# Max tiles of four heads by one masked addition and one maximum, an earlier copy of u, and reordered row loads in an attention and feed-forward kernel

## The edit

Of the tiles on the diagonal, those with four heads are now masked by one addition in place, with the mask broadcast over the heads, and reduced by one maximum, in place of four instructions that each mask and reduce one head; their price is raised. ScalarE's copy of `u` comes ahead of the normalising activations of its slot. In the first batch SyncE issues the last maximum rows ahead of the second group's stack loads for the next batch, not behind them; in later batches the order stays.

```diff
-    price = [nh * (w + 110) if diagonal else nh * w + 110 for _, _, nh, _, w, diagonal in max_tiles]
+    price = [2 * (nh * w + 110) if diagonal and nh == GH else nh * (w + 110) if diagonal else nh * w + 110
+             for _, _, nh, _, w, diagonal in max_tiles]
+    NARROW = [n for n, tile in enumerate(max_tiles) if tile[2] == GH]
...
                 store_group(b, 1)
                 if not pre:
                     load_piece(0)
-                if pre:
-                    load_stacks(b + 1, 1)
                 if b == 0:
                     max_rows(b, 3)
                 if pre:
+                    load_stacks(b + 1, 1)
                     store_parts(b + 1, 1)
                 if b > 0:
                     max_rows(b, 3)
...
+                    if n > 0 and steps[n - 1][0] != qh:
+                        u_out(b, g, steps[n - 1][0])
+                    elif n == 0 and g > 0:
+                        u_out(b, g - 1, QH - 1)
                     if pre:
                         normalised(0, b + 1, slot)
                     if post:
                         normalised(1, b - 1, slot)
-                    if n > 0 and steps[n - 1][0] != qh:
-                        u_out(b, g, steps[n - 1][0])
-                    elif n == 0 and g > 0:
-                        u_out(b, g - 1, QH - 1)
...
-                if diagonal:
+                if diagonal and nh == GH:
+                    scores = bank[:, 0:nh * w].rearrange("p (h k) -> p h k", h=nh)
+                    nc.vector.tensor_tensor(scores, scores, mask_qk[:, NQ - w:NQ].rearrange("p (o k) -> p o k", o=1)
+                                            .broadcast_to([P, nh, w]), ALU.add).then_inc(s["narrow_masked"], 1)
+                    dve.wait_ge(s["narrow_masked"], (b * G + g - 1) * len(NARROW) + NARROW.index(n) + 1)
+                    last = nc.vector.tensor_reduce(dst, scores, AX, ALU.max)
+                elif diagonal:
```

More of the change, by code:

```diff
@@ L321, in build @@
                  "split_step parts_stored b1_loaded "
-                 "scratch_ready scalar_took vector_took max_scores max_taken m_final m_split_step m_loaded "
+                 "narrow_masked scratch_ready scalar_took vector_took max_scores max_taken m_final m_split_step m_loaded "
                  "scores exped probs_used u_taken sums_loaded inv_ready inv_stored inv_loaded "
```

## The computation

```python
h = _layernorm(x) * (1 + ca) + sa
c_q = h @ W_dq;  Q = (c_q @ W_uq).reshape(B, S, 16, 16)
c_kv = h @ W_dkv
K = (c_kv @ W_uk).reshape(B, S, 16, 16);  V = (c_kv @ W_uv).reshape(B, S, 16, 16)
scores = einsum('bqhd,bkhd->bhqk', Q, K) / sqrt(16)
attn = softmax(where(causal, scores, -inf), axis=-1)
x = x + ga * (einsum('bhqk,bkhd->bqhd', attn, V).reshape(B, S, 256) @ W_o)
h = _layernorm(x) * (1 + cb) + sb
x = x + gb * (einsum('gmo,gho->gmh', einsum('gmh,goh->gmo', h, W1) + b1, W2) + b2)
```

## Baseline

| what | value |
|---|---|
| time, median of 3 (lowest to highest) | 1372.61 us (1370.91 to 1373.33) |
| the profiled execution, time and span | 1374.35 us, 1372.6 us |
| TensorE busy, granted clock | 1299.2 us (95%), 0.978 |
| VectorE, ScalarE, GpSimd busy | 1016.5 (74%), 795.7 (58%), 357.3 us (26%) |
| masked maximum of 128, 256, 384, 512 columns, mean | 321, 451, 576, 704 ns |
| `w<-sm,w` addition of 512 columns by VectorE, mean | 692 ns |
| `qs<-mrow` from issue to landing: least, median, most | 1.8, 1.9, 6.8 us |

### Profiler output for the unedited kernel

One profiled execution on the slowest core, in us unless ns is written; L12 is line 12 of the kernel. 1 busy time (PEld: TensorE's weight loads), 2 busy tenths in 40 slices (PEclk: granted clock), 3 DMA queues, 4 the chain that ended last, 5 costly groups with the idle time before them and its releaser, 6 DMA issues.

```text
span 1372.6 us, 25020 instructions
## 1 busy us (share of the span) xinstructions
PE 1299.2 (95%) x8776; PEld 640.8 (47%) x8776; DVE 1016.5 (74%) x3141; ACT 795.7 (58%) x1170; POOL 357.3 (26%) x365
## 2 busy tenths in 40 slices
PE   6889989999999999999999999999899999999996
PEld 3234435444554445444554445544455444544455
DVE  4887777877777877867778777778678777868724
ACT  4147655757557576565566575475654656645760
POOL 1300710146001560026301370014600165010203
PEclk9679999999999999999999999999999999999999
DMA  4770596309652286605764087621966137551141
GB/s 124 154 128 32 102 162 137 99 25 166 155 122 62 70 153 144 131 32 117 147 155 111 14 141 170 140 65 54 164 128 137 47 87 151 118 112 33 19 126 44
DMA packets 100492, 146.80 MB, mean 107 GB/s; under 512 B 18067, under 2 KB 55635, under 8 KB 100367
## 3 DMA queue, kind: packets, MB, share of 16 engines
q1 hardware_dynamic: 100367, 145.20, 49.5%
HBM read 101.26 MB, written 34.62 MB: 99 GB/s over the span
## 4 chain that ended last, share of the span: by engine, by line
PE 69%; DVE 15%; ACT 5%; DMA 4%; issue 4%; SPq 2%; POOL 1%; ACTq 0%; DVEq 0%; POOLq 0%
PE sm L1345 15%; PE u L1378 15%; PE st L1362 12%; DVE sm L985 5%; PE sm L1314 4%; PE sm L1272 4%; DVE mx L989 4%; PE sm L1293 4%; PE sm L1319 4%; PE st L1360 3%; ACT xn L857 2%; PE sm L1261 2%; PE sm L1267 2%; ACT prob L880 2%; DVE stats L952 2%
## 5 line engine op out<-in xcount | busy, mean ns | idle before, releaser
L880 ACT ACTIVATE prob<-st 128x1024 f32<-128x1024 f32 (+3 forms) x768 | 583.4, 809 | 325.8 <-PE st L1362 322.3
L985 DVE CUSTOM_DVE_ANT_0 sm<-sm,mask_qk 128x128 f32<-128x128 f32 x992 | 465.7, 513 | 149.5 <-PE sm L1345 145.6
L1345 PE MATMUL sm<-ks,qs 96*128 96x512 bf16 (+3 forms) x1536 | 449.3, 335 | 10.2 <-DVE mx L985 6.2
L1362 PE MATMUL st<-qs,ks 99*128 99x512 bf16 (+3 forms) x1536 | 407.4, 328 | 1.3 <-ACT prob L880 1.1
L989 DVE TENSOR_REDUCE mx<-sm 128x1 f32<-128x512 f32 (+2 forms) x534 | 344.9, 683 | 49.6 <-PE sm L1345 47.3
L1378 PE MATMUL u<-prob,vs 128*32 128x512 f32 (+3 forms) x3072 | 327.2, 499 | 8.5 <-ACT us L868 8.1
L1345 PEld LDWEIGHTS sm<-ks,qs 96*128 96x128 bf16 x1536 | 140.7, 98 | 261.8 <-issue 72.3
L1360 PE MATMUL st<-mask_kq,ident_b 128*128 128x128 bf16 x1024 | 205.3, 221 | 17.2 <-DMA qs<-mrow 11.5
L1362 PEld LDWEIGHTS st<-qs,ks 99*128 99x128 bf16 x1536 | 149.5, 98 | 115.2 <-issue 15.9
L709 POOL TENSOR_TENSOR rstd<-var,half 128x8 f32<-128x8 f32 x14 | 23.0, 1642 | 561.8 <-DVE var L969 561.8
L985 DVE DVE_READ_ACCUMULATOR2_ANT mx<- 128x1 f32 x992 | 137.8, 139 | 0.1
(11 more groups left out here) (146 smaller groups left out, 1038.6 us busy)
## 6 DMA issues: line engine op xcount, KB each, us to landing
qs<-parts_scratch SPq DMA_DIRECT2D x186, 128.0 KB, 4.6
ks<-parts_scratch SPq DMA_DIRECT2D x186, 128.0 KB, 7.3
parts_scratch<-parts SPq DMA_DIRECT2D x30, 768.0 KB, 4.1
w<-L_ffn_W_dram SPq DMA_DIRECT2D x16, 1024.0 KB, 5.3
uc<-us SPq DMA_DIRECT2D x124, 64.0 KB, 2.4
xa<-L_attn_x_dram SPq DMA_DIRECT2D x7, 1024.0 KB, 5.6
w<-L_attn_x_dram SPq DMA_DIRECT2D x7, 1024.0 KB, 5.7
w<-inv_scratch SPq DMA_DIRECT2D x14, 512.0 KB
```

Source lines behind the costliest of these rows:

```text
L880: nc.scalar.activation(prob[:, n % 2, 2 * pair:2 * pair + 2, q0:NQ], st[:, pair, :, q0:NQ], ACT.Exp, scale=SCALE).then_inc(s["exped"], 1)
L985: last = nc.vector.tensor_tensor_reduce(out=scores, in0=scores, in1=mask_qk[:, NQ - w:NQ], scale=1.0, scalar=LOWEST, op0=ALU.add, op1=ALU. ...
L1345: last = mm(bank[:, j * w:(j + 1) * w], qs[0:ROWS, h, qb * P:(qb + 1) * P], ks[0:ROWS, h, k0:k0 + w], start=not masked, stop=True, skip_gr ...
L1362: last = mm(st[:, pair, j, q0:NQ], ks[:, h, kb * P:(kb + 1) * P], qs[:, h, qh * NQ + q0:(qh + 1) * NQ], start=not diagonal, stop=True, ski ...
```

## Timing with the edit

Change in run time: +1.6%.

The kernel became slower: 1395.57 us against 1372.97 us, medians of four runs each, a ratio of 1.0161 with a 95% interval of 1.0136 to 1.0187.

What follows compares the result with a forecast made beforehand. The prediction took TensorE, busy 95% of the span at a granted clock near full, to bound the kernel, so only its waits could be won. Sum: 1372.6 - 4.9 - 5 + 3, about 1365.7 us, range 1360 to 1372.

Steps and rivals of the forecast that it cites:

- The way to a slower kernel that the forecast named, 1381 us: Over half of VectorE's 25 us reaches TensorE through the three-bank ring, copy's gain given back: about 1381 us; slower 0.07.
- That VectorE's extra work would cost TensorE 3 us: 62 tiles of four heads: 1.4 us for 1.0, some 25 us more on VectorE; 3 us added for TensorE.
- That the changed prices would shift a few tiles, either way: Tiles among slots: the changed prices shift a few, either way; no size in the sum.
- That the low waits would show how much TensorE could lose: Ahead of the scores: TensorE's waits for masked maxima, 6.2 us, are small now, so 3 us is added.
- That rows sent ahead of the stack loads would save 4.9 us: First batch: last rows land in about 2 us, not 6.8, with the second stack load behind them; 4.9 us saved.
- That the earlier copy of u would save 5 us: Seven batches: copy before two normalising activations cuts each wait about 0.98 us; counted 0.7 us a batch, 5 us saved.

## Review

### Why the prediction was wrong

A gain of 6.9 us, to 1365.7 us, was forecast with 80% for faster; the kernel became 22.6 us slower. The main cause is the tile of four heads, by its instructions and by its price together. With both put back, and the earlier copy of u and the reordered rows kept, the kernel took 1372.77 us, 22.8 us less than the change. Part of this depends on the order of the rows: with the old order put back and the rest of the change kept, the kernel took 1386.19 us. Against the copy of u alone, that puts the tile of four heads at about 13 us in the old order (ratios to the kernel before of 1.0096 and 1.0004), and at 21 to 23 us in the new one. The way to a slower kernel that the forecast named, 1381 us, had over half of VectorE's extra work pass through the ring of banks to TensorE, and the copy's gain given back; it holds part of the mechanism, but neither the prices nor the load of b1.

**That VectorE's extra work would cost TensorE 3 us.** This term was mis-sized, and too small. The work itself was forecast well: some 25 us more, and VectorE's busy time rose by 22.4 us. One addition of 512 columns and one maximum take 1.33 us where four fused maxima of 128 columns followed each other every 0.25 us, 0.96 us in all. But 74% busy did not mean slack at the right moments. VectorE empties a ring of three banks in order, so a late tile delays every bank behind it. The new instructions alone, in the old slots, cost 6.2 us by the medians and 3 us by the ratios to the kernel before; in the profiles they lengthen each steady batch (the second to the seventh) by 0.9 us, 5.4 us in six.

The Trainium skill, in Perfetto Trace Analysis, Optimizing Scalar/DVE Operations, says that each VectorE instruction has a data-access overhead and that "Grouping and performing larger operations can improve throughput if the engine is saturated." This case's trace does not show a gain from it: the grouped form passes over the tile twice, 1.33 us, and the fused form once, 0.96 us, and the engine was not saturated.

**That the changed prices would shift a few tiles, either way.** This step failed most. The raised price changes which tiles stand in 27 of the 48 slots, and an extra tile in front of a side task can make that task wait for a bank. With the prices changed alone, so with the old maxima in the new slots, the kernel cost 8.9 us more than in the old slots (7.5 us by the ratios), and 1.2 us of it came in every steady batch apart from the slots that wait for rows. In that kernel slot 14 shows how: it received a tile worth 0.22 us of TensorE and grew by 0.59. Which tile stands ahead of which task was fixed by the list of prices and could have been counted ahead of the run; it was set to zero because its sign was unknown.

**That the low waits would show how much TensorE could lose.** The 6.2 us that was read ahead of the scores was one line of several; the side tasks waited too, their projections most, on this line of the kernel before:

```profile
PE sm L1272 <- DVE mx L985: 7.0, 13, 0.7
```

All of TensorE's waits for VectorE's maxima came to 21.0 us before and 31.3 us after, 5.4 us of it behind b1. More of the loss stands in no wait: the same 8776 matmuls show 14.6 us more of busy time. Some of that is time at a lower clock, but in a steady batch apart from the slots that wait for rows, where the granted clock stays full, the busy time rose from 149.3 to 150.9 us and the length from 153.3 to 155.0. A start that is late by less than the recorded length of the matmul ahead of it counts as busy. With the old maxima in the new slots, the start in slot 14 was 0.37 us late (0.59 - 0.22) and 0.20 us was marked as waiting.

The Trainium skill, in Perfetto Trace Analysis, Identifying the Most-Contended Engine, warns that the busy share of matmuls is no good measure of the distance to the limit, because matmuls are pipelined. The trace agrees: busy time rose by 14.6 us with the count of matmuls unchanged.

**That rows sent ahead of the stack loads would save 4.9 us.** The wait of 5.8 us for the rows did go. What was missed stands one entry further in SyncE's order: the load of b1 now goes out at 188.8 us, behind the stack loads, and not at 183.1. VectorE waits 7.2 us for it, and TensorE 5.4 us for VectorE, after which its granted clock was 0.56 for a while; the slot grows by 7.4 us. The step itself was right in size where b1 is out of the way: with maxima and prices put back and b1 issued ahead of the stacks the kernel took 1365.5 us, 5.3 us less than with the copy of u alone, 1370.8 us. In the changed kernel the new order even cost 9.4 us by the times; the profiles place 2.2 us of that in the first batch, and the rest is open.

**That the earlier copy of u would save 5 us.** Its wait fell from 8.1 us to 1.6 to 1.9 us in every kernel that has it, and a steady batch, apart from the slots that wait for rows, became 0.7 us shorter, as forecast. The times do not show the gain: the copy alone gave a ratio of 1.0004 (0.9985 to 1.0023), at best 2 us. Where the rest went is open; the waits for rows outside the first batch, 5.0 to 7.2 us in the four profiles with the old tiles, differ by only half as much.

**What stays open.** The instructions alone and the prices alone cost 6.2 and 8.9 us, both together 22.8. Outside the two slots of a steady batch in which TensorE waits for the last group's rows they nearly add up, 2.4 us a batch against 0.9 and 1.2, and 2.4 us in six batches is about 15 us. The remainder of some 8 us is in the range of the waits for the last group's rows in the later batches: those two slots were together 12 us longer than undisturbed ones in the profile of the change, 1 us with maxima and prices put back. In both kernels these rows go out 1.9 us ahead of the first exponential of slot 36 in each of the six batches; what differs is the landing of the last of the three, 4.0 to 8.1 us after the first was issued in the change and 3.1 to 5.6 us with both put back. In all eight profiles the two slots were 7 to 12 us longer where the tile's instructions or prices are changed and 1 to 5 us longer where neither is. That points to the change. But each kernel has one profile, and that of the kernel with both put back is of its fastest execution, 1367.94 us, so no run here settles whether the change causes this or single executions differ.

### What to carry to other kernels

When several tiles share a ring of buffers with other tasks, a tile that takes VectorE a third of a microsecond longer can be paid for wherever the next task needs the bank behind it; the engine's mean busy share, 74% here, did not show that. A list of prices that places work is itself a change: compare the order before and after, task by task, ahead of judging the instruction it goes with. And when an entry of an in-order queue is moved, look at everything that the entries moved back now stand in front of.

### What was not expected of the hardware

A short wait can cost more than itself, as the windows of the kernel after show around the last group's rows of the sixth batch (window: length, busy time of TensorE, its weight loads, VectorE, ScalarE and GpSimd with their counts, granted clock, share of the DMA engines, GB/s):

```profile
1004.00:1009.00 5.00, 2.15 (x10) 1.52 (x10) 2.16 (x7) 0.00 (x0) 0.00 (x0) 0.92 0.93 336
1010.00:1016.00 6.00, 6.00 (x26) 3.34 (x25) 2.27 (x6) 2.64 (x3) 0.00 (x0) 0.59 0.02 7
```

TensorE waited 3.42 us for rows while the DMA engines were 93% busy with other traffic. Then it ran at a granted clock of 0.59 on average over the next stretch, most of it at the lower of its two levels, 1.2 GHz. A scores matmul of 512 columns took 0.63 us there, and about 0.38 us in the rest of that batch. Slots 36 and 37 took 13.8 us together in that batch and 7.7 us in the two steady batches without such a wait: 6.1 us more with a wait of 3.4.
